# Attention: last key tile filled with zeros to 128 keys, weighting with 32 value columns instead of 17

### What is the reference?

```python
# x: (4, 512, 256), ctx: (4, 1601, 256); both layers, the second one with biases
Q = split(layernorm(x) @ Wq, 16); K = split(ctx @ Wk, 16); V = split(ctx @ Wv, 16)
scores = einsum("bhqd,bhkd->bhqk", Q, K) / sqrt(16)
out = einsum("bhqk,bhkd->bhqd", softmax(scores, axis=-1), V)
x = x + merge(out) @ Wo
x = x + ffn(layernorm(x))
```

### What does the change do?

The key buffers in SBUF grow from 1601 to 13 x 128 columns, and the new columns are set to zero. The last tile's values for the missing keys are zero, its column of ones too. The score, the exponential and the weighting of the last tile then use 128 partitions instead of 65. The buffer of values becomes flat with 15 columns more at its end, and a weighting matmul loads 32 columns that start at its head's 17, so it takes the first 15 of the head that follows; the output rows that they give are not read.

```diff
--- before.py
+++ after.py
@@ -25,6 +25,7 @@
 NU = B * NG
 GD = G * HD
 VW = HD + 1
+COLUMNS = 32
 E = 8
 I = 256
 LAYERS = 2
...
@@ -188,11 +189,12 @@
         class Quad:
             LOADS = (2 * len(PASSES) * DUO + 1) * 16
+            SETS = DUO + 2
             def __init__(self, st, l, r):
-                self.keys = sb(st, f"a{l}_kst{r}", [DEPTH, DUOS, NKEY], F32R)
+                self.keys = sb(st, f"a{l}_kst{r}", [DEPTH, DUOS, KT * P], F32R)
                 self.queries = sb(st, f"a{l}_qst{r}", [DEPTH, DUOS, S], F32R)
-                self.values = sb(st, f"a{l}_va{r}", [P, KT, G, VW])
+                self.values = sb(st, f"a{l}_va{r}", [P, KT * G * VW + COLUMNS - VW])
                 self.loaded, self.l = sem(f"a{l}_loaded{r}"), l
             def load(self, sp, u):
...
@@ -201,14 +203,17 @@
                         at = slice(x * HALF + s * HD, x * HALF + (s + 1) * HD)
                         for dst, src in ((self.keys, kparts[self.l][kpart]), (self.queries, qparts[self.l][qpart])):
                             duos = one(src, u).rearrange("o (j x d) n -> x d (o j) n", x=DUO, d=HD)
-                            sp.dma_start(plain(dst[at]), duos[x]).then_inc(self.loaded, 16)
-                sp.dma_start(self.values[:].rearrange("p t j d -> p (t j d)"),
+                            sp.dma_start(plain(dst[at, :, 0:duos[x].shape[-1]]), duos[x]).then_inc(self.loaded, 16)
+                sp.dma_start(self.values[:, 0:KT * G * VW],
                              one(vals[self.l], u).rearrange("o p n -> p (o n)")).then_inc(self.loaded, 16)
-            def ones(self, eng, done):
+            def ones(self, pool, eng, done, before):
                 for at in (HALF - 32, P - 32):
-                    eng.memset(plain(self.keys[at:min(at + 32, DEPTH)]), 1.0).then_inc(done, 1)
+                    eng.memset(plain(self.keys[at:min(at + 32, DEPTH), :, 0:NKEY]), 1.0).then_inc(done, 1)
+                pool.wait_ge(done, before + DUO)
+                eng.memset(plain(self.keys[:, :, NKEY:KT * P]), 0.0).then_inc(done, 1)
+                eng.memset(self.values[:, KT * G * VW:], 0.0).then_inc(done, 1)
         class Projections:
...
@@ -348,13 +353,15 @@
                         if l:
                             bring_back(0)
-                        nc.gpsimd.memset(vst[:, :, KT - 1], 1.0).then_inc(last_set, 1)
+                        nc.gpsimd.memset(vst[:, :, KT - 1], 0.0).then_inc(last_set, 1)
                         pool.wait_ge(last_set, 1)
+                        nc.gpsimd.memset(vst[0:KTILES[-1][1], :, KT - 1, :, HD:VW], 1.0).then_inc(last_set, 1)
+                        pool.wait_ge(last_set, 2)
                         nc.gpsimd.memset(vst[:, :, 0:KT - 1].rearrange("p g t j d -> p g (t j) d")[:, :, :, HD:VW], 1.0).then_inc(ones_set, 1)
                         pool.wait_ge(ones_set, 1)
-                        first.ones(nc.gpsimd, ones_set)
+                        first.ones(pool, nc.gpsimd, ones_set, 1)
                         if l:
-                            pool.wait_ge(ones_set, 3)
+                            pool.wait_ge(ones_set, 1 + Quad.SETS)
                             for b in range(1, B):
                                 bring_back(b)
...
@@ -805,11 +812,10 @@
                         def weigh(u, r, t):
-                            kn = KTILES[t][1]
                             for j in range(G):
-
-                                last = nc.tensor.matmul(o_ps[32 * j:32 * j + VW, :], va[r][0:kn, t, j, :],
-                                                        prob[(t % 2 if t < KT - 1 else 2) * G + j][0:kn, :],
+                                at = (t * G + j) * VW
+                                last = nc.tensor.matmul(o_ps[COLUMNS * j:COLUMNS * (j + 1), :], va[r][:, at:at + COLUMNS],
+                                                        prob[(t % 2 if t < KT - 1 else 2) * G + j][:],
                                                         start=(t == 0), stop=(t == KT - 1), tile_position=(0, 32 * j))
                             last.then_inc(pv_done, 1)
...
@@ -819,7 +825,7 @@
                             done = 0
                             pe.wait_ge(shift_in, (u + 1) * SHIFT * 16)
-                            for t, (k0, kn) in enumerate(KTILES):
+                            for t, (k0, _) in enumerate(KTILES):
                                 for j in range(G):
                                     n, bank = t * G + j, score[(r + t * G + j) % NS]
                                     at = slice(j % DUO * HALF, j % DUO * HALF + STACK + SHIFT)
...
@@ -827,7 +833,7 @@
                                     if t == TURN_AT and j == 0 and runs:
                                         turn_max(u + 1, (r + n) % NS)
                                         pe.wait_ge(rows_ready, u + 2)
-                                    nc.tensor.matmul(bank[0:kn, :], kst[r][at, j // DUO, k0:k0 + kn], qst[r][at, j // DUO, :],
+                                    nc.tensor.matmul(bank[:], kst[r][at, j // DUO, k0:k0 + P], qst[r][at, j // DUO, :],
                                                      start=True, stop=True).then_inc(s_ready, 1)
                                     if j == 2 and t == 0 and behind:
                                         pe.wait_ge(exp_done, u * SLOTS + NS)
...
@@ -888,7 +894,7 @@
                             nc.scalar.copy(o_sb[:], o_ps[:]).then_inc(o_free, 1)
                         def step(u, r, ahead, behind, second):
-                            for t, (k0, kn) in enumerate(KTILES):
+                            for t in range(KT):
                                 if t == KT - 1:
                                     act.wait_ge(pv_done, u * KT + 3)
...
@@ -898,8 +904,8 @@
                                     act.wait_ge(pv_done, u * KT + t + 1)
                                 for j in range(G):
                                     act.wait_ge(s_ready, u * SLOTS + t * G + j + 1)
-                                    nc.scalar.activation(prob[(t % 2 if t < KT - 1 else 2) * G + j][0:kn, :],
-                                                         score[(r + t * G + j) % NS][0:kn, :], ACT.Exp, scale=SCALE
+                                    nc.scalar.activation(prob[(t % 2 if t < KT - 1 else 2) * G + j][:],
+                                                         score[(r + t * G + j) % NS][:], ACT.Exp, scale=SCALE
                                                          ).then_inc(exp_done, 1)
                                     if t == TURN_AT - 1 and j == G - 1 and ahead:
                                         rows(u + 1, (r + t * G + j + 1) % NS, True)
```

More of the change, by code:

```diff
@@ L392, in _ @@
                         sp.wait_ge(v_out, 16 + 1)
-                        sp.wait_ge(ones_set, 3)
+                        sp.wait_ge(ones_set, 1 + Quad.SETS)
                         first.load(sp, 0)
@@ L701, in _ @@
                         for r in range(1, RING):
-                            quads[r].ones(nc.gpsimd, ones_set)
-                            pool.wait_ge(ones_set, DUO * r)
+                            quads[r].ones(pool, nc.gpsimd, ones_set, Quad.SETS * (r - 1))
+                            pool.wait_ge(ones_set, Quad.SETS * r)
                         nc.gpsimd.memset(zero[:], 0.0).then_inc(zeroed, 1)
@@ L739, in _ @@
                         for r in range(1, RING):
-                            sp.wait_ge(ones_set, DUO * r)
+                            sp.wait_ge(ones_set, Quad.SETS * r)
                             quads[r].load(sp, r)
```

### Where does the old version spend its time?

The page is one execution under the profiler, slowest core; times in us unless marked ns, Lnnn a source line. Parts: engine busy times, 40 slices in busy tenths (PEclk is TensorE's granted clock), DMA queues, the critical chain, the costliest instruction groups (busy, mean ns, idle before and its releaser), DMA issues. The chain is left out here.

```text
span 2197.7 us, 31473 instructions
## 1 busy us (share of the span) xinstructions
PE 1947.0 (89%) x11628; PEld 1121.4 (51%) x11628; DVE 1481.3 (67%) x2071; ACT 1197.3 (54%) x2299; POOL 272.1 (12%) x298
## 2 busy tenths in 40 slices
PE   6876999999999868879788599999999998789999
PEld 5742333333333256768577233333333333578888
DVE  4676888888888155456466688888888861754544
ACT  3314777777777722234333077777777775323332
POOL 1020000000000003512460200000000000022322
PEclk9977999999999979999799599999999996899999
DMA  5685444443532040253367823535352502000001
GB/s 205 250 222 148 60 64 63 61 67 56 71 53 44 23 131 27 91 170 95 100 242 235 185 30 54 72 51 78 45 82 42 82 4 63 24 15 29 15 15 39
DMA packets 109081, 187.06 MB, mean 85 GB/s; under 512 B 30018, under 2 KB 75754, under 8 KB 108804
## 3 DMA queue, kind: packets, MB, share of 16 engines
q1 hardware_dynamic: 103668, 168.15, 35.7%
q0 software_dynamic: 5264, 16.91, 2.3%
HBM read 114.41 MB, written 70.07 MB: 84 GB/s over the span
## 5 line engine op out<-in xcount | busy, mean ns | idle before, releaser
L929 DVE TENSOR_REDUCE a_part_max<-a_run 128x2 f32<-128x1024 f32 x768 | 907.8, 1221 | 176.0 <-PE a_run L774 175.6
L901 ACT ACTIVATE a_prob<-a_score 128x512 f32<-128x512 f32 (+1 forms) x1664 | 869.7, 601 | 261.1 <-PE a_score L830 261.0
L830 PE MATMUL a_score<-a_qst,a_kst 50*128 50x512 f32 (+1 forms) x1664 | 606.3, 456 | 55.6 <-DMA a_qst<-a_max_rows 22.0
L830 PEld LDWEIGHTS a_score<-a_qst,a_kst 50*128 50x128 f32 (+1 forms) x1664 | 265.3, 183 | 558.4 <-ACT a_prob L901 486.5
L774 PE MATMUL a_run<-a_kst,a_qst 48*128 48x512 f32 (+1 forms) x2048 | 508.4, 415 | 30.8 <-DVE a_part_max L929 22.4
L811 PE MATMUL a_o_ps<-a_prob,a_va 128*17 128x512 f32 (+1 forms) x3328 | 444.7, 606 | 3.5 <-ACT a_prob L901 1.4
L774 PEld LDWEIGHTS a_run<-a_kst,a_qst 48*128 48x128 f32 x2048 | 246.0, 194 | 102.6 <-DVE a_part_max L929 67.9
L711 POOL TENSOR_TENSOR a_max_cols<-a_neg_max,a_zero 128x16 fp32r<-128x16 f32 x32 | 7.1, 222 | 1102.9 <-DVE a_neg_max L939 1102.9
L1821 DVE TENSOR_TENSOR golden_hidden<-golden_sg,golden_ups 128x512 f32<-128x512 f32 x64 | 43.9, 687 | 126.0 <-PE golden_ups L146 84.7
L1772 ACT ACTIVATE golden_sg<-golden_gps 128x512 f32<-128x512 f32 x64 | 38.3, 598 | 147.8 <-PE golden_gps L146 147.7
L811 PEld LDWEIGHTS a_o_ps<-a_prob,a_va 128*17 128x17 f32 (+1 forms) x3328 | 56.1, 95 | 111.4 <-issue 64.8
(11 more groups left out here) (249 smaller groups left out, 1867.2 us busy)
## 6 DMA issues: line engine op xcount, KB each, us to landing
a_kst<-kparts SPq DMA_DIRECT2D x192, 200.1 KB, 7.5
kparts<-p_parts SPq DMA_DIRECT2D x32, 800.5 KB, 8.0
vals<-p_vst SPq DMA_DIRECT2D x8, 1768.0 KB, 6.0
a_va<-vals SPq DMA_DIRECT2D x32, 442.0 KB, 11.0
a_qst<-qparts SPq DMA_DIRECT2D x192, 64.0 KB, 7.8
cx<-in_ctx SPq DMA_DIRECT2D x6, 1536.0 KB
qparts<-p_parts SPq DMA_DIRECT2D x32, 256.0 KB, 5.0
sorted_in<-so_nothing POOLq DMA_DIRECT2D x1, 5120.0 KB, 28.1
```

Source lines behind the costliest of these rows:

```text
L830: nc.tensor.matmul(bank[0:kn, :], kst[r][at, j // DUO, k0:k0 + kn], qst[r][at, j // DUO, :], start=True, stop=True).then_inc(s_ready, 1)
L901: nc.scalar.activation(prob[(t % 2 if t < KT - 1 else 2) * G + j][0:kn, :], score[(r + t * G + j) % NS][0:kn, :], ACT.Exp, scale=SCALE).th ...
L929: ins = nc.vector.reduce_max(part_max[r][:, at:at + DUO, a], run[n % NRS][:], AX_X)
```

### How long did it take before?

| what | value |
|---|---|
| time, median of three runs | 2215.41 us (2199.47 to 2226.93) |
| profiled execution, its own time | 2199.52 us |
| its span | 2197.7 us |
| TensorE matmul busy | 1947.0 us (89%) |
| VectorE busy | 1481.3 us (67%) |
| ScalarE busy | 1197.3 us (54%) |
| weighting matmuls, busy | 444.7 us, x3328 records |
| granted clock, 220 to 715 us (attention, layer 0) | 1.00 |
| granted clock, 1320 to 1815 us (attention, layer 1) | 1.00 |
| mean granted clock of the span | 0.943 |

### What happened to the run time?

The edit cost 0.8% of the run time.

The changed kernel takes 2229.09 us, median of 20 runs (2217.9 to 2245.26); the kernel before, timed in turn with it, 2208.54 us (2195.51 to 2228.86, 20 runs). The ratio is 1.008 with a 95% interval of 1.0057 to 1.0103, or 17.7 us, 12.6 to 22.7. The change makes the kernel slower by a little, well under 2%. The profiled execution spans 2228.7 us at a mean granted clock of 0.929, before 2197.7 us at 0.943.

The account below looks back on a forecast made before the run. One chain of scores and weighting on TensorE was taken to bound the attention stage. Longer loads and exponentials summed to 5 to 9 us on 2215 us; the prediction was 2219 us, range 2194 to 2243.

Parts of the forecast that it names:

- The forecast loads and exponentials: Attention stage: weighting loads 5 us, last tile's score loads 2 us counted, exponentials 1.5 us; sum given as 5 to 9 us.
- The weighting lies on the chain that sets the pace: Attention, each key tile: next score starts only after the 0.99 us weighting, so additions are paid nearly in full, 416 times.
- only the first of a weighting's loads counts: Weighting, 17 to 32 columns: some 12 ns more per load, only the first exposed; 416 x 12 ns = 5 us.
- The last key tile adds 6.8 us at most in its score loads: Last key tile: four score loads grow 53 ns each, 2 us counted; exponentials 590 to 602 ns, 1.5 us, partly hidden.
- The matmuls themselves don't change: Scores and weighting: moving columns stay 512, so the matmuls themselves should not change, only their weight loads.
- The extra memsets: Start of a stage: the added memsets lie off the chain that bounds the pace.
- The granted clock is full through most of the stage: Attention stage: the granted clock is full through most of it, so no gain was counted on there.
- The slower rival: Weighting: eight loads one behind the other, each 12 ns longer, 40 us, 2255 us; slower by over 2%: chance 0.07.
- the faster: Weighting: a load filling 32 columns no longer shows, 95 ns fall away 416 times, 2175 us; faster by over 2%: 0.08.

### Why was the prediction right, and where a term was off?

The prediction was 2219 us with a range of 2194 to 2243, within 2% of the 2215 us then known; 2229 us was measured. It was right that the time stays within 2%, and in its first cause. That cause is the wider stationary side on the chain of every key tile, and it makes the kernel 9 us slower: a step of the attention went from 36.08 to 36.36 us, 32 steps give 9.0, and at equal granted clock the runs lie 9.4 us apart. Loads of 32 columns instead of 17 give 5.6 us of it, scores of 128 keys instead of 65 in the last tile 3.6. The forecast loads and exponentials sum to 5 to 9 us. That sum is 2220 to 2224 us, so the 2219 us stands a little below it. The number came out as close as it did partly by luck: the kernel before took 2208.5 us in 20 runs, not 2215, so the slowdown was 17.7 us and not 4. What was left out is a second cause that is about as large, half clock in the last step of each layer.

- *The weighting lies on the chain that sets the pace, and a longer load ahead of it is paid in full.* Right. A load of 32 columns takes 108 ns instead of 95, and with the 128-key tile undone and only the wide loads left, each key tile's period was 7 to 17 ns longer and a step took 36.26 us instead of 36.08: 32 x 0.175 us = 5.6 us against the 5 us forecast. That only the first of a weighting's loads counts is right too: the second round of its matmuls and the next score both come 12 ns later. The Trainium skill, "TensorE: Matmul & The Clock Gate", section "LDWEIGHTS (loading the stationary operand)", says that a load's time goes by its columns and not by its rows. The trace agrees: loads of 32 columns take 108 ns with 65 rows as with 128.
- *The last key tile adds 6.8 us at most in its score loads, of which 2 count, beside 1.5 us of exponentials, partly hidden.* The sum comes out by luck, its parts do not. With the wide loads undone and only the 128-key tile left, a step took 36.19 us, 0.11 us more: 3.6 us in 32 steps. All of it comes behind two of the four scores, 58 and 54 ns each step; the other two hide. The exponentials, which took 603 ns instead of 590, came later by those same 112 ns and added nothing. So the scores were counted too low and the exponentials too high.
- *The matmuls themselves don't change, as the moving side stays at 512 columns.* For the weighting the record bears it out: its second four matmuls last 592 ns with 17 columns as with 32. For the third and fourth score of the last tile it does not: they last 498 ns with 128 keys, 438 with 65. Each starts together with its load, which grew by 53 ns, so the runs don't tell which of the two was paid.
- *The extra memsets are off this chain.* The trace agrees: setting the new columns takes 0.21 and 0.11 us for each buffer, and GpSimd then sat idle for 6.5 us (layer 0) and 8.8 us (layer 1) until VectorE's next maxima. No run tested them alone.
- *The granted clock is full through most of the stage, so no gain is counted on there.* This step failed: the clock was put at nothing, and it lost time. The clock was read in the steps that search for the next maxima. In each layer's last step, without that search, TensorE is busy 15.7 of 18.2 us instead of 35.3 of 36.4, and the granted clock falls to half at a moment that differs from trace to trace: a key tile then takes 4.06 us instead of 2.60. In the profiled pair the two last steps together took 17.8 us longer after the change. Over all runs with a recorded clock the changed kernel is 15.3 us slower in the mean (2228.3 to 2213.0 us): 9.4 us at equal clock, and 6 us by a mean clock of 0.932 instead of 0.936. In the 20 and 20 runs of the result the means are 19.6 us apart, so the clock's share was some 10 us there (an estimate: the clock of those 20 runs of the kernel before was not recorded).
- *The slower rival, eight loads of a weighting in a row, 40 us; the faster, a load that vanishes, 40 us.* Neither happened: 13 ns are paid once per weighting.

That half clock in the last step costs the changed kernel time was shown by filling that step with matmuls that nobody reads: in the changed kernel the granted clock then stayed at 1.00 in both last steps, and the time was 2213 us instead of 2229, although the fill is work of its own. It was not shown why the changed kernel has less clock than the kernel before. Wide loads in the last step don't take it by themselves: with 32 columns there and 17 elsewhere the mean clock was 0.938, about as with 17 throughout (0.937). But with 17 in the last step and 32 elsewhere it was 0.936, above the changed kernel's 0.932, so they are not cleared of all share. With the fill the changed kernel even had more clock (0.947) than the kernel before with it (0.942).

### What carries over to other kernels?

Before a load is called hidden, look at what stands ahead of it: here each weighting's load began only when the score ahead of it was through, and 13 ns in its first load cost 5.6 us over 416 weightings. Padding a ragged tile to full size is not free because the moving side is unchanged: the stationary side got 63 columns more, and twice per step that lay on the chain. And read the clock in the stage's thinnest step, not in its mean: a last step that has lost one of its tasks can drop to half clock and move the time by more than the change does; compare runs at equal clock before blaming the code.

### What did the runs show of the hardware that was not expected?

The granted clock takes two values in all nine traces, 1.00 and 0.50 of 2.4 GHz. "TensorE: Matmul & The Clock Gate" of the Trainium skill, section "What's actually happening", names these two states, and the trace agrees (0.50 in the last step of layer 1 of the changed kernel, 1.00 in most of the step before).

Most of the spread from run to run of the kernel before is this clock: in the 75 runs with a recorded clock the spans go from 2187 to 2241 us, and their correlation with the mean clock is -0.99. With the last step filled the spread shrank to 2205 to 2217 us, at the same median (2210.6 against 2208.7 us in that job). And stretches of half clock were seen where TensorE had as much to do as in the neighbouring steps: in the kernel before with the fill, an early step of layer 0 took 41.1 us instead of 36.1 and one of layer 1 39.8; with 65 keys and 32 columns, an early step of layer 1 took 39.9 us instead of 36.3.
